# Encoder stage: the order in which weights and x are loaded and split at the start of each half

## What was changed

In the first half SP loads the first weights, then the first quarter of x, then the second weights, then the other three quarters and the small parameter tables, all inside the loop. ACT splits the first weights, then the first eighth of x, then three eighths, the second weights, four eighths, the third weights. A split of x no longer waits until PE has finished the whole previous half: split u waits until PE has left unit u of the last chunk (`w_free`, which starts at seven so that the first half passes), and only the last one waits for the whole chunk. The waits for the parameter tables move to their first use, and ACT's table set is loaded at the start by name. DVE's program order of the low parts is as before.

```diff
-    def load_x(sp, half):
-        for q in range(4):
+    def load_x(sp, half, qs=range(4)):
+        for q in qs:
             sp.dma_start(hid[0][:, q, :], dram["x_t"][half, :, q * 4:(q + 1) * 4, :]).then_inc(x_in[q], 16)
...
         def _(sp):
-            sp.dma_start(ln_cols[:, :, :, :], dram["ln_cols"]).then_inc(params_in, 16)
-            sp.dma_start(b2_cols[:, :], dram["b2_cols"]).then_inc(params_in, 16)
-            load_x(sp, 0)
...
                             sp.dma_start(raw[:, u % 2], dram["enc_w"][ci, u]).then_inc(raw_full[u % 2], 16)
+                            if u == 0 and kind == TOP:
+                                with sp.If(half < NHALF - 1):
+                                    load_x(sp, 0, (0,))
+                            if u == 1 and kind == TOP:
+                                with sp.If(half < NHALF - 1):
+                                    load_x(sp, 0, (1, 2, 3))
+                                    sp.dma_start(ln_cols[:, :, :, :], dram["ln_cols"]).then_inc(params_in, 16)
+                                    sp.dma_start(b2_cols[:, :], dram["b2_cols"]).then_inc(params_in, 16)
...
         def _(act):
-            act.wait_ge(params_in, 32)
+            act.preload_act_table_set("gelu_and_others")
             with act.Fori(0, NHALF) as half:
-                for u in range(XU):
+                def split_x(u):
                     act.wait_ge(x_in[u // 2], half * 16 + 16)
-                    if u == 0:
-
+                    if u < UNITS - 1:
+
+                        act.wait_ge(w_free, half * (CHUNKS * (UNITS - 1)) + (u + 1))
+                    else:
                         act.wait_ge(acc_done, half * (4 * CHUNKS))
                     act.activation(a_hi[:, u * UNIT_K:(u + 1) * UNIT_K, :], x_unit(u), ACT.Copy
                                    ).then_inc(x_hi_done, 1)
...
                         for u in range(UNITS):
+                            if kind == TOP and u in (1, 2):
+                                for xu in ((1, 2, 3), (4, 5, 6, 7))[u - 1]:
+                                    split_x(xu)
...
                             else:
-                                act.wait_ge(w_free, half * (CHUNKS * (UNITS - 1)) + ci * (UNITS - 1) + max(u - 1, 0))
+                                act.wait_ge(w_free, half * (CHUNKS * (UNITS - 1)) + ci * (UNITS - 1) + (UNITS - 1 + max(u - 1, 0)))
                             act.activation(w_hi[:, u % 2], raw[:, u % 2], ACT.Copy).then_inc(w_hi_done, 1)
+                            if kind == TOP and u == 0:
+                                split_x(0)
+                            if kind == TOP and u == 2:
+                                act.wait_ge(params_in, 32)
...
         def _(pe):
+            pe.sem_inc(w_free, UNITS - 1)
...
             dve.sem_inc(turn_free, 2)
-            dve.wait_ge(params_in, 32)
...
                         if kind == TOP:
 
+                            dve.wait_ge(params_in, 32)
                             dve.wait_ge(s_out[1], half * S_OUT)
```

## The computation

```python
# enc, for the real and for the imaginary side (x is r_x, 1024 x 2048; W1, W2 are 2048 x 2048)
h = jax.nn.gelu(_ln(x @ W1.T + b1, g, be), approximate=False)
return (h @ W2.T + b2).reshape(Bsz, N, D)
# and, of the top network, the part of concatenate([z, r_x]) @ W_top1 + b_top1 that belongs to r_x
```

## Where the time went without the edit

| what | value |
|---|---|
| time, median of 3 runs | 3220.27 us (3218.28 to 3220.36) |
| the profiled execution | 3220.84 us, span 3219.1 us, mean granted TensorE clock 0.967 |
| PE busy | 3000.2 us, 93% of the span |
| DVE, ACT, POOL busy | 1320.9, 1054.7, 1019.0 us |
| weight split `w_hi` on ACT, mean of one | 1061 ns |
| weight low part `w_lo` on POOL, mean of one | 2420 ns |
| loads of `raw`, 512 KB, median from issue to landing | 3.5 us |

### Profiler output for the unedited kernel

The page is one execution under the profiler, slowest core; times in us unless marked ns, Lnnn a source line. Parts: engine busy times, 40 slices in busy tenths (PEclk is TensorE's granted clock), DMA queues, the critical chain, the costliest instruction groups (busy, mean ns, idle before and its releaser), DMA issues. The chain is left out here.

```text
span 3219.1 us, 39106 instructions
## 1 busy us (share of the span) xinstructions
PE 3000.2 (93%) x15288; PEld 2465.6 (77%) x15288; DVE 1320.9 (41%) x1857; ACT 1054.7 (33%) x1482; POOL 1019.0 (32%) x480
## 2 busy tenths in 40 slices
PE   7999999998999999999799999699999789998687
PEld 5787788877877788888588888588888667776565
DVE  1104343201111433320255665534334239999732
ACT  2112233212111322221233332323333237776532
POOL 3444444443444444444333333123222140000000
PEclk9999999999999999999899999899999899999788
DMA  4332223433322333333411010214452352225100
GB/s 144 111 102 97 92 92 117 138 138 123 115 100 98 95 98 104 104 118 124 168 42 41 28 42 15 97 57 160 150 206 93 112 206 85 94 100 219 40 1 13
DMA packets 116303, 328.28 MB, mean 102 GB/s; under 512 B 16082, under 2 KB 49874, under 8 KB 104916
## 3 DMA queue, kind: packets, MB, share of 16 engines
q1 hardware_dynamic: 109396, 283.51, 25.5%
q0 software_dynamic: 6784, 43.06, 3.8%
HBM read 260.47 MB, written 66.06 MB: 101 GB/s over the span
## 5 line engine op out<-in xcount | busy, mean ns | idle before, releaser
L229 POOL TENSOR_TENSOR w_lo<-raw,w_hi 128x1024 fp32r<-128x1024 f32 x272 | 658.2, 2420 | 897.0 <-ACT w_hi L197 897.0
L197 ACT ACTIVATE w_hi<-raw 128x1024 fp32r<-128x1024 f32 x272 | 288.5, 1061 | 1152.5 <-PE acc L263 1142.4
L261 PE MATMUL acc<-w_hi,a_hi 128*128 128x512 f32 x1152 | 456.6, 396 | 43.5 <-POOL w_lo L229 33.9
L263 PE MATMUL acc<-w_hi,a_lo 128*128 128x512 f32 x1152 | 450.0, 391 | 0.0
L262 PE MATMUL acc<-w_lo,a_hi 128*128 128x512 f32 x1152 | 449.9, 391 | 0.0
L261 PEld LDWEIGHTS acc<-w_hi,a_hi 128*128 128x128 f32 x1152 | 217.2, 189 | 99.4 <-issue 34.3
L263 PEld LDWEIGHTS acc<-w_hi,a_lo 128*128 128x128 f32 x1152 | 217.0, 188 | 46.3
L262 PEld LDWEIGHTS acc<-w_lo,a_hi 128*128 128x128 f32 x1152 | 217.3, 189 | 43.3
L559 PE MATMUL qk_acc<-s_hi,qk_hi 128*128 128x512 f32 x512 | 205.2, 401 | 23.2 <-POOL s_lo L526 19.7
L261 PE MATMUL acc<-b_hi,w_hi 128*128 128x512 f32 x512 | 203.2, 397 | 1.6 <-DVE hid_i L337 1.6
L261 PE MATMUL acc<-a_hi,w_hi 128*128 128x512 f32 x512 | 200.0, 391 | 3.2 <-POOL w_lo L229 3.2
(11 more groups left out here) (265 smaller groups left out, 6451.1 us busy)
## 6 DMA issues: line engine op xcount, KB each, us to landing
raw<-enc_w SPq DMA_DIRECT2D x272, 512.0 KB, 3.5
s_raw<-s_t SPq DMA_DIRECT2D x32, 1024.0 KB, 7.4
a_t<-a_out SPq DMA_DIRECT2D x64, 512.0 KB, 5.0
a_in_sb<-a_t POOLq DMA_DIRECT2D x32, 1024.0 KB, 5.1
late_w<-piece SPq DMA_DIRECT2D x18, 512.0 KB, 5.4
hid_r<-x_t SPq DMA_DIRECT2D x8, 1024.0 KB, 9.3
s_t<-hid_r SPq DMA_DIRECT2D x32, 256.0 KB, 3.7
s_t<-hid_i SPq DMA_DIRECT2D x32, 256.0 KB, 3.8
```

The costliest lines, as they stand in the source:

```text
L197: act.activation(w_hi[:, u % 2], raw[:, u % 2], ACT.Copy).then_inc(w_hi_done, 1)
L229: pool.tensor_tensor(w_lo[:, u % 2], raw[:, u % 2], w_hi[:, u % 2], ALU.subtract).then_inc(raw_free, 1)
L261: pe.matmul(acc[t][:, :], s_hi, m_hi, start=(k == 0), stop=False)
L263: mm = pe.matmul(acc[t][:, :], s_lo, m_hi, start=False, stop=(k == KT - 1))
```

## Expected

PE sets the pace except where it waits for first operands, at the start and where the batch's second half begins; 3220.3 less 11, half a microsecond given back, was stated as 3209.5 us, 8 in 10 between 3205.5 and 3214.5.

## On the chip

Change in run time: -0.21%.

The kernel after takes 3213.27 us (median of 13 runs, 3209.93 to 3217.88) against 3220.13 us before (13 runs): a ratio of 0.9979, 95% interval 0.997 to 0.9988, so 0.21% or 6.9 us faster. The profiled execution took 3211.72 us.

The account below looks back on a forecast made before the run.

Parts of the forecast that it names:

- The start gains some 11 us: Encoder start: weights, x, one ACT split and one DVE low part let PE start near 11, not 22.21 us.
- The later splits of x fit beside PE's first units: Encoder start: second unit's weights ready near 17.7 us, when PE's slow first unit ends near 18, so no stop.
- the strongest counter-case: PE stops after each of the first two units, 5 us each in both halves: about 3227 us; chance of slower 0.03.
- At the boundary there is nothing to gain: Where the batch's second half begins: weights still issued behind the last stores, so at best 0.5 us of 11.64 gained.
- The weight split and POOL's part bind at the boundary as before: Start of the batch's second half: ACT's weight split, 1.06 us, then POOL's low part still set PE's wait.
- at worst 1 us is lost: Start of second half: x's first low part falls beside POOL's work, 3387 ns rather than 1220, about 1 us lost.
- half a microsecond in the sum: The amount given back in the forecast sum, after the 11 us gained at the start.

## Looking back

### Why the prediction was right in its direction and its start, and where its sizes were off

The main cause of the measured outcome: PE's first product comes at 11.06 us instead of 22.21, and that needs both halves of the change. With only the loads reordered the first product came at 23.23 us, with only ACT's splits reordered at 21.83, and neither kernel was faster than before (ratios 1.0008 and 1.0003, both intervals including 1); both had ACT's table set loaded at the start by name, so that part gave nothing by itself. Only when the first weights land first, and ACT also splits them while x is under way, does the chain shrink to one piece of x, one split and one low part.

- *The start gains some 11 us, PE beginning near 11.* Right: 11.15 us, by the sum of landing (8.5), ACT split (1.06) and DVE part (1.22). One reading in it was off without consequence: POOL's low part, which came last in the kernel before, took 3.3 us there (18.70 to 21.97) and not 2.4, since DVE's low parts ran beside it.
- *The later splits of x fit beside PE's first units.* Right. The second unit's low part, forecast for about 17.7, was done at 18.08 and PE took it up at 18.27, so 0.19 us were to spare; the strongest counter-case, that PE would stop again after each of the first two units, did not come about. PE's waits over the encoder's first half hold none of that kind. Its time of about 3227 did not follow from its own price, which no row gave: four stops of 5 us on 3209.5 would be 3229.5.
- *At the boundary there is nothing to gain, because the new half's weights stand behind the last stores.* Right, and the runs show it. When these weights were issued ahead of the stores in the changed kernel, PE's gap fell from 13.13 to 5.04 us and the time to 0.995 of the kernel before (interval 0.9933 to 0.9967). The same move in the kernel before left the gap at 11.69 us and the ratio at 1.0, since there ACT's eight splits of x ended at the same moment as the landing of the weights (802.66 and 802.71 us). The change took one of two coinciding limits away, and the other alone kept the gap. The prediction named only the late weights.
- *The weight split and POOL's part bind at the boundary as before, at worst 1 us is lost; half a microsecond in the sum.* (That sum, 3220.3 less 11 and half a microsecond given back, is 3209.8; the forecast of 3209.5 has the boundary at 0.2.) This term was mis-sized, and its binding step was wrong: the loss is 1.49 us (gap 11.64 to 13.13), and what PE waits for last is now DVE's first low part of x, not POOL's part of the weights. ACT's new order puts the split of x behind that of the weights, so DVE's part begins 0.9 us into POOL's and ends at 799.06, 2.54 us long where 1.22 is its usual time: that is 0.93 us of the loss. The weights also took 0.55 us longer from issue to split (4.70 against 4.15); in the two kernels with only half of the change they landed 4.71 and 5.11 us after their issue, against 4.04 before. Why is open.
- *Not in the sum at all:* DVE's evictions. The wait of PE for them rose from 2.8 to 3.4 us in each half, and 3.3 to 3.4 stood in all four kernels that have the changed kernel's DVE program, against 2.8 in the two that have the old one: 1.2 us lost over both halves. DVE's instructions in those chunks are the same, only their place in the program is another; the cause is not settled.

- *Not in the sum either:* PE's pace after a wait. Both kernels have one more wait, for POOL's low part of weights that are issued behind the 4 MB of x for the next half. After it PE's products come 0.43 us apart instead of 0.23 for a while, at a granted clock of 0.51, that is the lower of the two levels (1.2 GHz of 2.4). First the kernel before, then the kernel after: the first product behind the wait, the stretch at the slow pace (columns: stretch, its length, busy us of PE with the number of products, granted clock, DMA share, GB/s) and the encoder's last product.

```profile
657.24 0.79 PE L261 MATMUL acc<-a_hi,w_hi 128*128 128x512 f32 x1 [3.23 <-POOL w_lo L229]
657.24:660.35 3.11, 3.11 (x8) 0.51 0.55 169
1574.35 0.39 PE L263 MATMUL acc<-a_hi,w_lo 128*128 128x512 f32 x1
```

```profile
646.98 0.79 PE L277 MATMUL acc<-a_hi,w_hi 128*128 128x512 f32 x1 [3.29 <-POOL w_lo L244]
646.98:653.01 6.03, 6.03 (x14) 0.51 0.55 174
1567.57 0.39 PE L279 MATMUL acc<-a_hi,w_lo 128*128 128x512 f32 x1
```

The slow stretch was 3.1 us long before and 6.0 after, and the lead of the kernel after fell from 10.26 to 8.88 us there. In the profiled executions of three kernels with parts of the change or with the weights moved it was 3.5 to 3.7 us long, so the 6.0 is no fixed price of the change; what sets its length is open.

So of the 11.15 us at the start, 0.2 went in the first units, 1.4 in this slow stretch, 1.5 at the boundary and 1.2 at the evictions: 6.8 us were left at the encoder's last product (1574.35 less 1567.57), where 10.8 were forecast. The measured medians differ by 6.9 us, with 3.9 to 9.7 by the interval. That the two agree so closely is chance: behind the encoder, where the change touches nothing, the two profiled executions took 1644.7 and 1642.4 us, and all six profiled ones between 1640.9 and 1646.9. The forecast of 3209.5 us was 3.8 too low and stayed inside its range, 1.2 us from the upper end, although the terms that were missing or too small all went the same way.

### What to carry to other kernels

A start-up chain is worth the order of its first landings and its first conversions together: reorder both or neither, since here each alone was worth nothing. Where a stall ends in two chains at nearly the same moment, one experiment that removes the second chain as well shows what the first was worth: the earlier splits gave nothing at the boundary until the weights also came early, and then 6.65 us (a gap of 11.69 us without them and 5.04 with them). Before an overlap between DVE and POOL is counted as free, see in the trace how long either takes beside the other.

### What the runs showed of the hardware that was not expected

- **DVE and POOL hold each other up.** A low part of x on DVE takes 1.2 us alone and 2.5 to 3.4 us when POOL's `w_lo` runs; POOL's takes 2.4 us alone and up to 3.5. At the boundary of the changed kernel DVE's part began at 796.52, POOL's ended at 797.98, and DVE's ended 1.08 us after that, nearly its whole time alone. The Trainium skill, "SBUF — State Buffer", section "SBUF: two separate sides", says that VectorE and GpSimd share a port pair as an exclusive lock, so that an operation of VectorE with two SBUF inputs waits until a GpSimd operation that reads SBUF has ended, and the other way round. By that, the trace agrees.
- **Loads issued behind stores in one queue land later.** At the boundary of the changed kernel the last of four 256 KB stores, issued at 788.97, landed at 793.08, and the weights, issued at 789.79, landed at 794.37, 4.59 us after their issue; issued ahead of the stores they took about 3.4 us. The Trainium skill, "DMA: Bandwidth & Descriptors", section "Queues, rings and completion order", says that each DMA engine takes a ring's descriptors in order; the two landings agree. They would also fit loads and stores that share the DMA engines, which no run here tells apart.
- **DVE pauses 2.5 to 2.6 us where its loop over the halves begins again.** The pause between the last eviction and the first low part of x was 2.50 us in the kernel before, 2.54 with the weights moved there, 2.59 with the loads alone, and 2.63 with the weights moved in the changed kernel, where the operand had been ready for 7 us. With the weights early it is half of the 5.04 us that are left. The Trainium skill, "Runtime: NRT & Kernel Launch", section "Instruction fetch mechanics", says that a taken branch to a page outside the two that are held must wait for a fetch. That would fit. In the trace of the changed kernel with the weights moved, the DMA view from 786.5 to 790.5 us counts one packet on each of two instruction queues; that they were DVE's is not shown.
- **The same start does not give the same pace.** PE's first products come 0.43 us apart and later ones 0.23. The granted clock does not tell it here: the view gives 1.00 for 11.06 to 14.62 us of the kernel after, where it gives 0.51 for the same spacing after the later wait. Two kernels whose first product came within 0.12 us of each other (11.06 and 11.18) had begun 32 and 26 products by 20 us; by the end of the first unit the second of them had lost 1.36 us of its lead over the kernel before, the first 0.14. So a microsecond of a gain at the start can be gone within the first unit, and these runs do not show why.
